# Scores by query tile with their masks behind, and an earlier load of the retention's constants

## The diff under test

The scores of the second query tile are one matmul per head of 256 columns instead of two of 128; the masks are added behind the scores instead of written ahead of them; the wait for a free score bank moves from the head of the unit to just ahead of its scores; and the three constants of the retention are issued behind the last exchange of the first attention, ahead of the wait for the retention's weights, instead of behind these weights.

```diff
             for u in range(DMA_FROM[FFN0], UNITS):
                 swap_pairs(sp, FFN0, u)
+            for m in late:
+                sp.dma_start(W[m][:, :], ins[m]).then_inc(s_late, 16)
 
             sp.wait_ge(s_acc.sem, s_acc.at(FFN0, UNITS))
             sp.wait_ge(*low_at(STREAM[[c for c in range(len(STREAM)) if SLOT_OF[c] == C_SLOTS][-1]]))
             for n, a, b in RETAINING:
                 sp.dma_start(raw_of((n, a, b)), ins[n][:, a:b]).then_inc(s_weight["ret"], 16)
-            for m in late:
-                sp.dma_start(W[m][:, :], ins[m]).then_inc(s_late, 16)
             rows(FFN0)
...
-            def masks(layer, u):
+            def bank_free(layer, u):
                 if u >= 2:
                     pe.wait_ge(p_exp.sem, p_exp.at(layer, u - 1))
...
-                for h in range(2):
-                    diagonal = S[u % 2][:, h, :].rearrange("p (a s) -> p a s", a=2)[:, :, 0:P]
-                    pe.matmul(diagonal, W["identb"][:, :], W["maskneg"][:, :].unsqueeze(1).broadcast_to((P, 2, P)),
-                              start=True, stop=False)
-
             def scores(layer, u):
                 pe.wait_ge(qk_rot.sem, qk_rot.at(layer, u + 1))
                 qk = two(qk_tile[u % QKS])
-                for q_at, k_at, at in ((0, 0, 0), (P, 0, P), (P, P, 2 * P)):
+                for q, (a, b) in enumerate(((0, P), (P, SC))):
                     for h in range(2):
                         r = slice(HD * h, HD * (h + 1))
-                        last = pe.matmul(S[u % 2][:, h, at:at + P], qk[r, 0, q_at:q_at + P], qk[r, 1, k_at:k_at + P],
-                                         start=False, stop=at == 2 * P)
+                        last = pe.matmul(S[u % 2][:, h, a:b], qk[r, 0, q * P:(q + 1) * P], qk[r, 1, 0:(q + 1) * P],
+                                         start=q == 0, stop=False)
+                for h in range(2):
+                    diagonal = S[u % 2][:, h, :].rearrange("p (a s) -> p a s", a=2)[:, :, 0:P]
+                    last = pe.matmul(diagonal, W["identb"][:, :], W["maskneg"][:, :].unsqueeze(1).broadcast_to((P, 2, P)),
+                                     start=False, stop=True)
                 last.then_inc(s_acc.sem, 1)
...
                 for u in range(UNITS + LAG):
-                    if u < UNITS:
-                        masks(layer, u)
                     if u > LAG:
                         turned(layer, u - LAG)
...
                         context(layer, u - LAG - 1)
                     if u < UNITS:
+                        bank_free(layer, u)
                         scores(layer, u)
```

## What the kernel has to compute

```
q, k = rope(xn @ q_w + q_b), rope(xn @ k_w + k_b)
scores = einsum('bhqd,bhkd->bhqk', q, k) / sqrt(64)
scores = where(causal, scores, -inf)
attn = softmax(scores); ctx = einsum('bhqk,bhkd->bhqd', attn, v)
...                                   # output projection, router, top 3 of 31 experts
x = x + 0.5 * ffn(layernorm(x))
x = x + retention(layernorm(x))       # rotary with rcos/rsin, scores * decay, group norm, gate
x = x + 0.5 * ffn(layernorm(x))
```

## Where the time went without the edit

| | |
|---|---|
| time, median of 3 runs | 347.47 us (346.41 to 349.91) |
| time of the profiled execution | 347.48 us |
| its span on the slowest core | 345.7 us |
| TensorE (PE) busy | 314.7 us, 91% |
| VectorE (DVE) busy | 277.5 us, 80% |
| ScalarE (ACT) busy | 252.8 us, 73% |
| GpSimd (POOL) busy | 195.0 us, 56% |
| chain that ended last | PE 32%, DVE 21%, POOL 16%, issue 13%, ACT 9%, DMA 7% |

### Its profile

The page is one execution under the profiler, slowest core; times in us unless marked ns, Lnnn a source line. Parts: engine busy times, 40 slices in busy tenths (PEclk is TensorE's granted clock), DMA queues, the critical chain, the costliest instruction groups (busy, mean ns, idle before and its releaser), DMA issues.

```text
span 345.7 us, 7673 instructions; the slowest of 8 cores (341.5 to 345.7 us)
## 1 busy us (share of the span) xinstructions
PE 314.7 (91%) x2568; PEld 273.0 (79%) x2568; DVE 277.5 (80%) x785; ACT 252.8 (73%) x722; POOL 195.0 (56%) x277
## 2 busy tenths in 40 slices
PE   8859999998986898988998898899999999989995
PEld 8648878786886788876787797678888778979994
DVE  3997999855678999996789757987874647999894
ACT  3867999869857697762755756777786787779992
POOL 2446799995473493045346744579899435342121
PEclk9987999999999899999999999999999999999999
DMA  6940533422947313422000000222121003802440
GB/s 145 257 140 31 166 112 105 135 67 62 280 100 202 87 49 111 111 73 62 0 2 3 0 3 0 75 79 90 64 91 36 31 2 72 236 33 65 141 152 16
DMA packets 19767, 30.12 MB, mean 87 GB/s; under 512 B 3088, under 2 KB 8208, under 8 KB 19600
## 3 DMA queue, kind: packets, MB, share of 16 engines
q1 hardware_dynamic: 17776, 27.08, 26.3%
q10 hardware_dynamic: 1952, 2.56, 2.8%
HBM read 22.15 MB, written 0.39 MB: 65 GB/s over the span
## 4 chain that ended last, share of the span: by engine, by line
PE 32%; DVE 21%; POOL 16%; issue 13%; ACT 9%; DMA 7%; SPq 1%; POOLq 0%; ACTq 0%; DVEq 0%
PE bank L1059 6%; POOL G L690 5%; PE scores L1122 4%; POOL E L646 4%; DVE gated L1757 4%; PE bank L1092 3%; PE transposes L1136 3%; PE bank L1149 3%; DVE V L1749 2%; DMA E<-E 2%; PE transposes L1059 2%; POOL E L649 2%; PE scores L1059 2%; POOL gated L715 2%; ACT G L836 2%
## 5 line engine op out<-in xcount | busy, mean ns | idle before, releaser
L690 POOL TENSOR_SCALAR G<-G,rinv 128x128 f32<-128x128 f32 (+1 forms) x128 | 55.4, 451 | 18.3 <-DVE rinv L1629 18.3
L836 ACT ACTIVATE G<-scores,negm 128x128 f32<-128x128 f32 (+1 forms) x128 | 52.1, 423 | 12.7 <-DVE negm L1635 12.5
L1757 DVE TENSOR_TENSOR gated<-V,gated 128x256 fp32r<-128x256 f32 x128 | 58.3, 459 | 2.1 <-POOL gated L715 2.1
L929 ACT ACTIVATE gated<-V 128x256 fp32r<-128x256 f32 x98 | 40.6, 414 | 19.7 <-DVE V L1749 14.7
L715 POOL TENSOR_SCALAR gated<-V 128x256 fp32r<-128x256 f32 x30 | 19.1, 638 | 61.3 <-DVE V L1749 44.5
L914 ACT ACTIVATE V<-scores,c_cols 128x256 f32<-128x256 f32 x86 | 39.4, 466 | 4.2 <-PE scores L1059 4.1
L646 POOL TENSOR_TENSOR E<-E 128x512 f32<-128x512 f32 x27 | 34.4, 1275 | 7.2 <-DMA E<-E 7.2
L1279 PE MATMUL transposes<-gated,hi_rew 128*128 128x256 f32 x124 | 34.7, 301 | 3.2 <-DVE gated L1757 3.1
L1279 PE MATMUL bank<-gated,hi_rew 128*128 128x256 f32 x124 | 33.1, 297 | 3.9 <-DVE gated L1757 3.4
L1122 PE MATMUL scores<-E 64*128 64x128 f32 x384 | 30.7, 294 | 4.9 <-POOL E L646 2.5
L1122 PEld LDWEIGHTS scores<-E 64*128 64x128 f32 x384 | 24.5, 191 | 11.3 <-issue 4.5
(11 more groups left out here) (321 smaller groups left out, 1024.1 us busy)
## 6 DMA issues: line engine op xcount, KB each, us to landing
E<-E SPq DMA_DIRECT2D x54, 128.0 KB, 2.1
PT<-gates SPq DMA_DIRECT2D x23, 256.0 KB, 4.3
E<-gates SPq DMA_DIRECT2D x13, 256.0 KB, 6.3
c_rwo<-gates SPq DMA_DIRECT2D x8, 256.0 KB, 4.3
C<-in_rew SPq DMA_DIRECT2D x4, 256.0 KB, 5.1
C<-in_rew ACTq DMA_DIRECT2D x4, 256.0 KB, 3.4
c_decay<-in_decay SPq DMA_DIRECT2D x1, 1024.0 KB, 9.5
E<-in_rew ACTq DMA_DIRECT2D x3, 256.0 KB, 2.9
```

What stands on the lines that cost most here:

```text
L690: last = pool.tensor_scalar(w, w, rinv[:, n % NPB, q, h:h + 1], 1.0, ALU.mult, ALU.mult)
L836: last = act.activation(prob[:, u % NPB, h, a:b], S[u % 2][:, h, a:b], ACT.Exp, bias=negm[:, u % 2, q, h:h + 1], accum_out=rsum[:, u % NPB ...
L929: act.activation(gated_hi(e), hsb[e % NH], ACT.Copy).then_inc(hi_out_act.sem, 1)
L1757: dve.tensor_tensor(gated_lo(e), hsb[e % NH], gated_hi(e).bitcast(F32), ALU.subtract)\
```

## Timing with the edit

Faster: a run takes 0.83% less time than it did.

| | before | after |
|---|---|---|
| time, median of 20 runs | 347.41 us (346.38 to 371.23) | 344.47 us (343.16 to 352.82) |
| ratio, 95% interval | | 0.9917 (0.9895 to 0.9940) |
| profiled execution: time, span of its slowest core | 347.48, 345.7 us | 343.34, 341.5 us |
| span, median of its 8 cores | 344.35 us | 340.65 us |

The kernel became faster by 2.9 us, 0.8%; forecast were 1.8 us, and 345.7 us with a range of 342.8 to 348.4 us. The profiled execution of after is one of the faster ones, so its gain (4.1 us) is somewhat more than that of the medians.

The account below looks back on a forecast made before the run. TensorE was taken as the limit in the last attention, GpSimd as pacing most units of the first. Sum: 347.5 - 2.3 (load) - 0.3 (scores) + 0.8 (starts and ends) = 345.7 us, range 342.8 to 348.4 us.

Parts of the forecast that it names:

- The term of the scores: Last attention: four of twelve weight loads go, columns stay equal; about 0.02 us per unit, 0.3 us gained over 16 units.
- The starts and ends of the attentions: Both attentions: masks between scores and VectorE's maximum aren't hidden at four ends; 1.6 us at most, half counted, 0.8 us lost.
- The term of the load: Behind the first attention's last exchange: constants start earlier, the gate table finds the queue empty, VectorE's 2.3 us wait goes.
- the moved load is the larger part: Of the change's two places, moving the constants' load was to gain most: 2.3 us, against 0.3 us from the scores.
- The named danger: First attention's drain: ScalarE's expert weights held 5.2 us behind the 1 MB of constants, ScalarE stalls, time 350.9 us.

## Looking back

### Why the prediction was right in its time and wrong in its parts

**What happened.** The change won 2.9 us (347.41 to 344.47 us, ratio 0.9917). With the scores and masks alone the kernel took 345.46 us (ratio 0.9938, 1.9 us), with the earlier load alone 346.36 us (ratio 0.9976, 1.0 us, with an interval that reaches to no gain). The main cause that the runs pin down is the order: the masks now stand between the scores and the projection of a later unit, and a unit of the last attention, where TensorE is the limit, takes 3.36 instead of 3.47 us, 1.7 us up to the fifteenth scores, of which 0.6 us are given back at the end. The second cause is that the gate table no longer leaves behind 1 MB of constants. A third part isn't pinned to a cause in full: with the scores and masks alone another 1.6 us were won ahead of the last attention, 0.4 of them already at the gate table.

**The term of the scores, 0.3 us, was mis-sized: it is 1.7 us.** The prediction counted columns and weight loads, found the columns equal and the loads hidden, and took 0.02 us per unit from the retention's scores of the same form. That was right for the form: with three matmuls of 128 columns per head and the masks behind, the unit took 3.37 us, so the form is worth 0.01 us. The failed step was the premise that TensorE's matmuls follow one another without a gap: it asked only what the scores cost, and not what the matmul behind them has to wait for. Before, the projection followed the scores, and its first matmul ended 0.32 us behind them where 0.12 us are usual; after, the masks follow. What differs is the follower, and with it the weight load. TensorE's weight loads (PEld) of the kernel before, behind the scores of the unit shown first above:

```profile
248.31 0.19 PEld L1059 LDWEIGHTS bank<-actH,hi_wq 128*128 128x128 f32 x1
248.41 0.19 PEld L1059 LDWEIGHTS bank<-actH,lo_wq 128*128 128x128 f32 x1
```

and of the kernel after (in brackets how long the loads stood idle before it):

```profile
247.13 0.11 PEld L1121 LDWEIGHTS scores<-c_maskneg,c_identb 128*128 128x128 bf16 x2 [0.33 <-issue]
```

Before, the projection's first load starts together with its matmul (248.31 us), the second 0.12 us ahead of its own (248.41 and 248.53), while the matmul before it still runs. After, it is the masks' load that starts together with its matmul (247.13 us). Loads of the kernel before over a longer stretch (ns: shortest/median/longest), for the masks' bf16 weights and for the projection's:

```profile
L1113 PEld LDWEIGHTS scores<-c_maskneg,c_identb x28: 96/99/147, 28.2 to 77.7; 128*128 128x128 bf16 x28
L1059 PEld LDWEIGHTS bank<-actH,hi_wq x11: 186/186/188, 31.6 to 73.2; 128*128 128x128 f32 x11
```

The pause behind the scores was 0.20 us where a load of 0.19 us followed, and is about 0.08 us where one of 0.10 us follows. That the load in the open is what TensorE pauses for is read from these rows, and no run changed the masks' type to test it. In both kernels the follower uses 128 rows of the array where the scores use 64, so that change alone doesn't explain the difference. The Trainium skill, "TensorE: Matmul & The Clock Gate", section "Weight-path perf modes — Fast Weight Load (FWL) and DoubleRow", has weights of 128 columns that aren't FP32 loaded about twice as fast; this trace agrees, with 99 ns for the bf16 weights against 186 ns.

**The starts and ends of the attentions, 0.8 us in all, were about right in sum and not in their places.** The prediction allowed each of the four at most 0.39 us, two masks, and counted half. At the end of the last attention alone 0.6 us are given back, 0.5 between the fifteenth and the last scores and 0.1 behind them; at the end of the first the table follows the last scores by 12.36 instead of 12.23 us; at the starts no loss is seen (in the first attention the fourth scores follow the first by 14.1 instead of 15.0 us, in the last the fourteen steps behind the first scores win 1.7 us). The cause was right, the masks between scores and maximum, but the unit that pays most is the fourteenth, on whose normalisation the last rotation waits: the chain of waits has its masks with 0.34 us, and with the old order put back in the last two units only 0.2 us came back.

**The term of the load, 2.3 us, has the right mechanism; alone it gave 1.0 us.** The rows follow the table by 1.5 instead of 5.1 us, VectorE's wait is gone on all cores, and between the table and the last attention 1.9 us are won with the load alone, 2.1 with the whole change. But the scores and masks alone already win 1.2 us there, so the load adds 0.9 to them. And the prediction read the wait on one core, the slowest: 2.3 us there, 1.55 us as the median of the eight. The time is set by whichever core is slowest. In the profiled execution with the load alone (350.50 us, the slowest of its ten) that core reached its table as late as 98.30 us, where the slowest core before reached it at 93.01 us: its first attention took longer, and in the drain behind it TensorE ran at half its clock for some two microseconds. So "the moved load is the larger part" was wrong by these medians, 1.0 against 1.9 us.

**The named danger was real, and priced too high for the usual case.** The expert weights beside the constants landed in 5.4 to 5.7 us on four of eight cores instead of 2.6 to 3.5, and ScalarE stood 1.0 to 1.4 us. Making the constants wait for that piece removed the stall and left the time as it was (344.58 us, ratio 0.9927). Once, on one core of the kernel with three score matmuls per head and the masks behind, the piece took 8.1 us, ScalarE stood 4.7 us, and that core ended some 4 us behind the other seven (345.8 us against 340.6 to 341.8). The Trainium skill, "DMA: Bandwidth & Descriptors", section "Issuing engines are not separate DMA queues", says that transfers from different issuing engines interleave on the same 16 DMA engines; the landing times, 5.4 to 5.7 instead of 2.6 to 3.5 us on those four cores, agree.

The sum came out within 1.3 us by luck: one term too small, the scores, and one too large, the load, stood against each other.

### What to carry to other kernels

Cost a reordering on TensorE by what follows each group: read the ends of the rows for the pause behind it, not only columns and counts of loads; here the order gave 0.10 us per unit and the form of the matmuls 0.01 us. A transfer's place in a queue is worth at most what the engine behind the next urgent transfer waits: here the rows came 3.6 us sooner, VectorE's wait of 1.55 us went, and the time fell by 1.0 us. Moving it can also hold up what then runs beside it. With eight cores and the slowest setting the time, read a gain on all of them.

### What was not expected of the hardware

- TensorE's granted clock falls early in the first attention on most cores, behind a pause of about 2.2 us before the second unit's scores. In 24 to 27 us it was 0.50 on core 7 before (1.2 GHz, half of 2.4 GHz), and matmuls of 512 columns took 0.63 instead of 0.40 us; in 27 to 31 us it was 0.60 there, while core 2 kept 1.00 throughout, behind a pause of 2.18 us.
- The same is seen in the drain of the first attention. With the load alone the clock fell to 0.50 on three of eight cores behind pauses of 1.80, 2.18 and 2.24 us, and stayed at 1.00 on a fourth behind one of 2.36 us; before, it stayed at 1.00 on all eight behind 1.26 to 2.30 us.
- The share of cores whose mean clock over a run is under 0.985 differs with the kernel: 60 of 352 before (8 to 23% in its three series of runs), 12 of 80 with the load alone, 2 of 56 with the scores and masks alone, 5 of 152 with the whole change. The first three units of the first attention don't explain it: with the old order put back in them it was 2 of 40, with no loss of time. What does is open.
